# A local cross-attention kernel: third y buffer, key weights in two halves, q's weights scaled by GpSimd, new order of work

## The diff under test

y gets a third buffer, in the room of V's weights, and ScalarE may run three pairs ahead of GpSimd's additions. The key weights load in two halves with a semaphore each, x's first part is issued before q's weights, and q's weights are scaled by GpSimd and not by ScalarE. Of the five matmuls that only keep PE at work in its wait in the front (two wide, three narrow), one wide and one narrow stay. The second pair's q projection waits for the first tile's copy of q alone. The order on ScalarE, DVE, GpSimd and PE is changed.

```diff
+        y_copies = (y_sb[:, 0], y_sb[:, 1], wkv[:, :, D:2 * D])
-        in_k = sem("in_k")
+        in_k = [sem(f"in_k_{c}") for c in range(C)]
# SyncE, front
-            sp.dma_start(wkv[:, :, 0:D], wkv_t_tiles[:, :, 0:D]).then_inc(in_k, 16)
+            for c in range(C):
+                sp.dma_start(wkv[:, c, 0:D], wkv_t_tiles[:, c, 0:D]).then_inc(in_k[c], 16)
+            load_x_t(0)
             sp.dma_start(wq[:], wq_t.rearrange("(p c) n -> p c n", p=P)).then_inc(in_q, 16)
-            load_x_t(0)
             load_x_t(1)
# ScalarE
-            act.wait_ge(in_q, 16)
-            for c in range(C):
-                nc.scalar.activation(wq[:, c], wq[:, c], ACT.Copy, scale=gq[:, c]).then_inc(wq_ready, 1)
...
-                wait_for(act, finished, p - 1)
-                nc.scalar.activation(y_sb[:, p % 2], ps_qy[:], ACT.Copy).then_inc(y_copied, 1)
+                wait_for(act, finished, p - 2)
+                nc.scalar.activation(y_copies[p % 3], ps_qy[:], ACT.Copy).then_inc(y_copied, 1)
...
-            squares(0)
             round_rows(1, rescale, v_table, 0)
             nc.scalar.activation(scaled_v, centre[1], ACT.Copy, scale=rescale[:]).then_inc(scaled_v_ready, 1)
+            squares(0)
             weigh(1)
+            copy_q(3)
             squares(1)
-            copy_q(3)
+            fill_table(table, 1, v_table, 0, range(NEIGHBOURS))
             squares(2)
-            fill_table(table, 1, v_table, 0, range(NEIGHBOURS))
+            copy_q(4)
             weigh(2)
-            copy_q(4)
...
-            copy_turned(1)
             weigh(4)
             copy_y(0)
+            copy_turned(1)
+            copy_y(1)
             copy_turned(2)
             weigh(5)
-            copy_y(1)
+            copy_y(2)
             copy_turned(3)
-            copy_y(2)
# DVE: weigh_pair(p) moves ahead of invert_total(p + 1) and multiply_keys for p = 1, 3 and 4; the end:
             multiply_keys(7)
+            invert_total(6)
             sum_heads_last(0)
-            invert_total(6)
+            weigh_late(6, 0)
+            sum_weights_last(0)
             sum_heads_last(1)
-            sum_weights_last(0)
-            weigh_late(6, 0)
             invert_last(0)
             weigh_late(6, 1)
+            sum_weights_last(1)
             weigh_late(7, 0)
-            sum_weights_last(1)
+            invert_last(1)
             finish_fifth()
-            invert_last(1)
             weigh_late(7, 1)
# GpSimd
+            pool.wait_ge(in_cx_t[0], 16)
+            pool.wait_ge(in_cx_t[1], 16)
+            pool.wait_ge(in_q, 16)
+            for c in range(C):
+                nc.gpsimd.tensor_scalar(wq[:, c], wq[:, c], gq[:, c], None, ALU.mult).then_inc(wq_ready, 1)
             pool.wait_ge(key_centred, 1)
...
             sum_weights(0)
-            add_eps(0)
-            bound_total(0)
             pool.wait_ge(v_table["rounded"], 1)
             pool.wait_ge(scaled_v_ready, 1)
             nc.gpsimd.tensor_tensor(rows[:, 1], scaled_v, rows[:, 0].bitcast(F32), ALU.subtract).then_inc(v_table["split"], 1)
+            add_eps(0)
+            bound_total(0)
...
-            add_x(0)
             sum_two(4)
             normalise(5)
             sum_third(4)
-            add_eps(6)
-            add_x(1)
+            add_x(0)
             sum_weights(6)
             bound_total(6)
-            add_x(2)
             normalise(6)
-            add_eps(7)
+            add_x(1)
             bound_last(0)
             sum_two_late(0)
             normalise_last(0)
             sum_third_late(0)
+            bound_last(1)
             sum_two_late(1)
-            bound_last(1)
+            normalise_last(1)
             sum_third_late(1)
-            normalise_last(1)
+            add_x(2)
             add_x(3)
             add_x(4)
# PE
-            stay_awake(2)
-            stay_awake(3, HALF)
-            pe.wait_ge(in_k, 16)
+            stay_awake(1)
+            stay_awake(1, HALF)
             pe.wait_ge(cx_g_ready, C)
-            project_rows(cx_g, 0, k_table)
+            project_rows(cx_g, 0, k_table, in_k)
...
             pe.wait_ge(in_x_t[X_T_OF[0]], 16)
-            pe.wait_ge(wq_ready, C)
+            pe.wait_ge(wq_ready, 1)
             project_q_tile(0, 0, ps_qy[:, 0], range(0, 1))
             shift_rest(0, k_table, 0)
+            pe.wait_ge(wq_ready, C)
             project_q_tile(0, 0, ps_qy[:, 0], range(1, C)).then_inc(first_q_ready, 1)
# PE, project_q
-                pe.wait_ge(q_copied, p)
+                if p == 1:
+                    pe.wait_ge(first_q_copied, 1)
+                else:
+                    pe.wait_ge(q_copied, p)
# PE, order of the middle
             project_q(5)
+            pick_keys(4)
             pick_values(1)
-            pick_keys(4)
...
             pick_keys(5)
+            project_out(0, 7)
+            turn(1)
             pick_values(3)
-            turn(1)
-            project_out(0, 7)
+            project_out(1, 7)
+            pick_values(4)
             turn(2)
-            pick_values(4)
             pick_keys(6)
-            project_out(1, 7)
+            project_out(2, 7)
             turn(3)
-            project_out(2, 7)
+            pick_values(5)
             pick_keys(7)
-            pick_values(5)
             project_out(3, 7)
...
             turn_late(2)
+            turn_late(3)
             project_out_late(1)
-            turn_late(3)
             project_out_late(2)
```

More of the change, by code:

```diff
@@ L750, in _ @@
             sum_heads(3)
+            weigh_pair(1)
             invert_total(2)
-            weigh_pair(1)
             multiply_keys(4)
             weigh_pair(2)
+            sum_heads(4)
             invert_total(3)
-            sum_heads(4)
+            multiply_keys(5)
             weigh_pair(3)
-            multiply_keys(5)
+            invert_total(4)
             sum_heads(5)
-            invert_total(4)
+            weigh_pair(4)
             multiply_keys(6)
-            weigh_pair(4)
             invert_total(5)
@@ L872, in add_x @@
                 pool.wait_ge(y_copied, p + 1)
-                nc.gpsimd.tensor_tensor(xs[:, 2 * p:2 * p + 2], xs[:, 2 * p:2 * p + 2], y_sb[:, p % 2],
+                nc.gpsimd.tensor_tensor(xs[:, 2 * p:2 * p + 2], xs[:, 2 * p:2 * p + 2], y_copies[p % 3],
                                         ALU.add).then_inc(finished, 1)
@@ L916, in _ @@
             add_eps(1)
+            sum_weights(1)
             normalise(0)
-            sum_weights(1)
+            bound_total(1)
             add_eps(2)
-            bound_total(1)
             spot_keys(MIDDLE, T)
@@ L928, in _ @@
             add_eps(5)
+            sum_third(0)
+            add_eps(6)
             normalise(2)
-            sum_third(0)
             sum_weights(3)
@@ L934, in _ @@
             sum_third(1)
+            sum_two(2)
             normalise(3)
-            sum_two(2)
+            sum_weights(4)
+            add_eps(7)
+            bound_total(4)
             sum_third(2)
-            sum_weights(4)
+            normalise(4)
             sum_two(3)
-            bound_total(4)
             sum_third(3)
             sum_weights(5)
-            normalise(4)
             bound_total(5)
-            add_x(0)
             sum_two(4)
@@ L969, in _, with project_rows @@
         def _(pe):
-            def project_rows(columns, kv, steps):
+            def project_rows(columns, kv, steps, loaded=None):
                 for c in range(C):
+                    if loaded is not None:
+                        pe.wait_ge(loaded[c], 16)
                     last = nc.tensor.matmul(centre[kv], columns[:, c], wkv[:, c, kv * D:(kv + 1) * D],
```

## What the kernel has to compute

```python
q = split(rmsnorm(x_tokens, gamma_q) @ Wq.T)
kn = rmsnorm(ctx, gamma_kv)
k, v = split(kn @ Wk.T), split(kn @ Wv.T)
mask = abs(ctx_pos - ctx_index_per_token[:, :, None]) <= 1
scores = einsum('bhqd,bhkd->bhqk', q, k) / sqrt(hd)
w = where(mask, square(relu(scores)), 0.0)
denom = maximum(w.sum(-1, keepdims=True), EPS_DEN)
out = einsum('bhqk,bhkd->bhqd', w / denom, v)
return x_tokens + merge_heads(out) @ Wo.T
```

## The kernel as it stood

| | before |
|---|---|
| time, median of 3 | 61.82 us (61.57 to 61.83) |
| the profiled execution's own time / its span | 61.94 / 60.1 us |
| PE busy | 54.7 us (91%) |
| DVE busy | 49.0 us (82%) |
| GpSimd (POOL) busy | 42.0 us (70%) |
| ScalarE (ACT) busy | 30.4 us (51%) |
| chain that ended last | PE 46%, DVE 15%, issue 13%, POOL 7%, DMA 6%, ACT 6% |

### One profiled run, no edit

One profiled execution on the slowest core, in us unless ns is written; L12 is line 12 of the kernel. 1 busy time (PEld: TensorE's weight loads), 2 busy tenths in 40 slices (PEclk: granted clock), 3 DMA queues, 4 the chain that ended last, 5 costly groups with the idle time before them and its releaser, 6 DMA issues.

```text
span 60.1 us, 1031 instructions
## 1 busy us (share of the span) xinstructions
PE 54.7 (91%) x287; PEld 44.3 (74%) x287; DVE 49.0 (82%) x57; ACT 30.4 (51%) x90; POOL 42.0 (70%) x83
## 2 busy tenths in 40 slices
PE   3999998999999999999999988979999999999920
PEld 2764785968789868785988666868887987888800
DVE  3154345999999999999999999999999999959220
ACT  0853763052899998998831570371337245042200
POOL 4700145403069999999999999698999986999300
DMA  0499999999999810000000000000400513013793
GB/s 0 79 279 291 288 302 316 343 373 380 365 350 353 297 59 12 0 0 0 0 5 0 0 0 11 0 0 0 174 0 0 174 40 135 0 52 127 251 341 106
DMA packets 7254, 8.27 MB, mean 138 GB/s; under 512 B 704, under 2 KB 6096, under 8 KB 7248
## 3 DMA queue, kind: packets, MB, share of 16 engines
q1 hardware_dynamic: 6784, 7.90, 40.3%
q10 hardware_dynamic: 464, 0.31, 1.7%
HBM read 6.11 MB, written 2.10 MB: 136 GB/s over the span
## 4 chain that ended last, share of the span: by engine, by line
PE 46%; DVE 15%; issue 13%; POOL 7%; DMA 6%; ACT 6%; SPq 2%; DVEq 0%; POOLq 0%; ACTq 0%
PE ps_qy L1080 15%; PE ps_qy L1027 8%; DMA wq<-wq_t 6%; PE ps_k L1005 6%; DVE prod L652 6%; PE ps_k L1080 4%; PE ps_t L1063 4%; DVE score L668 4%; DVE wv L711 3%; PE ps_v L1005 2%; PE ps_v L1063 2%; POOL onehot L821 2%; PE ps_v L1080 2%; POOL total_b L856 2%; PE ps_t L1027 1%
## 5 line engine op out<-in xcount | busy, mean ns | idle before, releaser
L1027 PE MATMUL ps_qy<-wq,xt 128*128 128x256 f32 x60 | 14.7, 383 | 0.4 <-ACT q L474 0.2
L1027 PEld LDWEIGHTS ps_qy<-wq,xt 128*128 128x128 f32 x60 | 10.9, 190 | 2.4 <-issue 1.3
L711 DVE TENSOR_TENSOR wv<-ps_v,weight_n 128x1536 f32<-128x1536 f32 (+1 forms) x8 | 12.3, 1538 | 0.2
L668 DVE TENSOR_REDUCE score<-prod 128x96 f32<-128x1536 f32 x7 | 12.1, 1726 | 0.2
L652 DVE TENSOR_TENSOR prod<-ps_k,q 128x1536 f32<-128x1536 f32 x7 | 12.2, 1740 | 0.0
L1080 PE MATMUL ps_qy<-wo,o_t 128*128 128x256 f32 x48 | 11.5, 382 | 0.4 <-ACT y_sb L446 0.3
L1080 PEld LDWEIGHTS ps_qy<-wo,o_t 128*128 128x128 f32 x48 | 8.8, 190 | 1.9 <-issue 0.9
L1005 PE MATMUL ps_k<-table,onehot 128*128 128x512 f32 (+1 forms) x34 | 8.6, 373 | 0.3 <-DVE prod L652 0.3
L430 ACT ACTIVATE wkv<-xs 128x256 f32<-128x256 f32 x16 | 6.6, 413 | 0.3
L1005 PE MATMUL ps_v<-table,onehot 128*128 128x512 f32 (+1 forms) x28 | 6.6, 359 | 0.1
L1005 PEld LDWEIGHTS ps_k<-table,onehot 128*128 128x128 f32 x34 | 5.7, 189 | 1.3 <-issue 0.6
(11 more groups left out here) (91 smaller groups left out, 77.2 us busy)
## 6 DMA issues: line engine op xcount, KB each, us to landing
xs<-x SPq DMA_DIRECT2D x4, 512.0 KB, 9.9
xt<-x_t SPq DMA_DIRECT2D x3, 512.0 KB, 8.1
y<-xs SPq DMA_DIRECT2D x6, 256.0 KB, 2.1
wkv<-wkv_t SPq DMA_DIRECT2D x2, 256.0 KB, 5.9
xt<-x_t SPq DMA_DIRECT2D x2, 256.0 KB, 4.0
index_all<-index_row SPq DMA_DIRECT2D x1, 512.0 KB, 9.7
wq<-wq_t SPq DMA_DIRECT2D x1, 256.0 KB, 3.6
index_all<-index_row SPq DMA_DIRECT2D x1, 256.0 KB, 5.1
```

What stands on the lines that cost most here:

```text
L668: nc.vector.tensor_reduce(score[:, p % 2], prod[:, p % 2].rearrange("p (n d) -> p n d", d=HD), AX_X, ALU.add).then_inc(scored, 1)
L711: return nc.vector.tensor_tensor(wv[:, p % 2, at].rearrange("p (n d) -> p n d", d=HD), values_bank(p)[:, at].rearrange("p (n d) -> p n d", ...
L1027: last = nc.tensor.matmul(to, xt[:, c, at + a * P:at + (a + 1) * P], wq[:, c], start=c == 0, stop=c == C - 1)
```

## Forecast, written ahead of the run

The prediction took PE (busy 91%) and DVE as full from about 10 to 52 us, leaving front and tail to move; gains of 0.2 (front), 0.1 (middle) and 0.2 (tail) took 61.82 to 61.3 us, range 60.5 to 62.1.

## On the chip

Change in run time: +1.2%.

| | before | after |
|---|---|---|
| time, median of 7 runs each | 61.82 us | 62.85 us |
| ratio after / before | | 1.0125 (95% interval 1.0075 to 1.0176) |
| the profiled execution's own time / its span | 61.94 / 60.1 us | 64.38 / 62.6 us |
| PE busy | 54.7 us (91%) | 56.0 us (89%) |
| DVE busy | 49.0 us (82%) | 48.6 us (78%) |

The kernel became slower, by about 0.8 us (0.0125 of 61.82). The ratio goes by the undisturbed executions, four of the changed kernel's seven, which took 62.49 to 62.85 us; its median of 62.85 is that of all seven.

A forecast was written before the change was run, and what follows sets the result against it.

The forecast's parts named there:

- The front gains about 0.2 us: Front: key rows rounded some 0.7 us earlier, but GpSimd's second half of q's weights near 8.1 leaves about 0.2 us gain.
- The key rows are rounded 0.7 earlier: Front: with key weights in halves and ScalarE free of scaling, key rows rounded near 5.6 us instead of 6.34.
- Middle and DVE's part of the tail gain 0.3 us: Middle: 0.1 us from fewer waits; tail: 0.2 us of DVE's 0.67 wait for GpSimd's last weights comes through.
- The last stores are safe by little: Tail: GpSimd's three late x additions would end near 57.2 us, just before DVE's last sums, so stores are not delayed.
- The strongest way to slower, 62.3 us,: Front and tail: q's weights 0.5 us late, pipeline starts 0.4 late, last stores 0.2 later; slower by over 0.5%: chance 0.17.

## Review

### Why the prediction was wrong

| kernel | DVE's first multiply | to its last sum | to the span's end | ratio of times |
|---|---|---|---|---|
| before | 9.63 | 48.32 | 2.15 | 1 |
| new front alone | 10.03 | 48.30 | 2.17 | 1.0076 |
| changed kernel (profiled with the clock at half in the front) | 11.80 | 47.95 | 2.85 | 1.0125 |
| changed, q's weights loaded first | 9.79 | 47.85 | 2.86 | 0.9971 |
| the same, and the sixth pair's store ahead of the third's | 9.08 | 47.86 | 2.26 | 0.9874 |

The columns are, in us: the start of DVE's first multiply, from there to the end of its last sum, and from there to the end of the span, each from one profiled execution; the ratios are from the repeated times.

**The main cause is the place of q's weights in the load order, and the store order comes second.** x's first 256 KB stand before q's weights, which are issued 0.94 us later (2.79 against 1.85) and land at 6.73 instead of 5.49. GpSimd then needs 1.83 us to scale them, so that the first q projection waits, 1.32 us in the profiled execution, and with it all that DVE does. With those two loads swapped back, and nothing else, the changed kernel went from 1.0125 to 0.9971 of the time before, 0.95 us. The second cause is at the other end: SyncE issues stores in the order of its program, the third pair's addition now comes last on GpSimd, and the sixth pair's finished sum waits behind it for 1.87 us (52.62 to 54.49). With that store moved ahead too, the kernel fell to 0.9874, another 0.6 us. The new order behind the front is a gain of 0.4 to 0.5 us, and it was hidden by both. The store moved with the weights still late was not run.

Two steps of the prediction failed, the front and the stores:

- *The front gains about 0.2 us.* This failed: the front lost 0.4 to 0.5. The step put the landing of q's weights at 6.4 and GpSimd's halves at 7.3 and 8.1. They came at 6.73, 7.85 and 8.74 in the changed kernel. But the landing is not the whole of it: with the new front alone on the kernel before, the weights landed at 6.33 and the halves were done at 7.46 and 8.35, and the kernel still took 0.47 us longer. What the step had wrong is the wait. It set only the second half against PE's use of it (8.28 before), while with the key rows early PE stands waiting for the first half: the kernel before used that half from 7.33 on, the new front alone at 7.59 and the changed kernel at 7.99. An estimate of 7.3 for a half that was already in use at 7.33 was no ground for a gain.
- *The key rows are rounded 0.7 earlier.* Right (5.53 against 6.34), and worth nothing while q's weights are later: what came early had to wait for what came late. With the weights loaded first, and in an execution with a fast key projection, DVE's first multiply came at 9.08 instead of 9.63.
- *Middle and DVE's part of the tail gain 0.3 us.* Right in kind, and a little small: from DVE's first multiply to its last sum it took 47.9 instead of 48.3 us, 0.4 to 0.5 less, and the wait of 0.67 us for GpSimd's last weights is gone. Counted from its first multiply, DVE finished its last one 1.3 us earlier (43.80 against 45.09), and most of that did not come through because PE's output projections were still to be done, as the prediction said. The third buffer, the wait for the first copy of q and the new orders were not tried apart. The list of changes is not exact in one point: for the fourth pair, DVE's weighing now stands behind the multiplication by the keys of the sixth, where it stood ahead of it.
- *The last stores are safe by little.* This failed too: the sum put them at nothing, and they cost 0.7 us (2.15 to 2.85). Only the date of GpSimd's third late addition was compared with DVE's last sum. What was left out is the queue: one store that waited held back a finished one behind it, and 256 KB more fell into the last block, in which the DMA engines were full (0.98 to 1.00 of the time from 58 to 61 us). Moving that store ahead gave 0.6 of it back.
- *The strongest way to slower, 62.3 us,* named late q's weights and late stores, and both came. Its 0.4 for the late start is what the new front alone showed (9.63 to 10.03), although the weights were only 0.3 later than estimated and not 0.5; its 0.2 for the stores was 0.7. A chance of 0.17 was too little for two conditions that each stood 0.2 us or less from turning.

The sum without the fall of the clock: 0.4 to 0.5 for the front, less 0.4 to 0.5 for the middle, plus 0.7 for the end, is about 0.7; measured was 0.8.

The Trainium skill, "DMA: Bandwidth & Descriptors", section "Specifications", gives about 358 GB/s as the HBM limit of one core. The stores stay below it: with the engines full they ran at 334 to 343 GB/s, which suggests that at the end it is bytes that count. As a limit on all traffic this trace does not bear it out, since the loads of the changed kernel's front averaged 397 GB/s over one slice of 1.57 us. Stores over other queues were not tried.

### What to carry to other kernels

A load that an engine must still work on before PE can use it belongs ahead of one that PE takes as it is; and when work goes to a slower engine, ask first when that engine is free: with the weights loaded early, GpSimd with 1.83 us beat ScalarE with 0.90, which stood behind the key rows, by starting 1.4 us earlier. Date every piece that a wait is made of, and the first one above all. When an addition is moved back, look at the queue that stores its result: stores on one queue left in program order here (a sum done at 52.62 went out at 54.49), so a finished tile must not stand behind a waiting one. And where two terms of a sum each lie 0.2 us from a limit, weigh the case in which both cross it.

### What the runs showed of the hardware

Two things about PE's clock. In the profiled execution of the changed kernel PE stood still from 6.67 to 7.99 us, and the granted clock fell from 1.0 to 0.5 (1.2 GHz) in it; the two q matmuls behind took 1.19 us, where in the new front alone, at 1.0, they took 0.67. From the first of them to DVE's first multiply it took 3.81 us (7.99 to 11.80) instead of 2.44 (7.59 to 10.03). So the wait of 1.3 us brought 1.4 us more behind it. The Trainium skill, "TensorE: Matmul & The Clock Gate", Part 1, says that "the default state is throttled, and activity releases the throttle"; the rows agree in that the clock fell in a standstill.

The other is that the front is fast or slow in a way that the granted clock does not show. The run with q's weights first and the run with the store moved as well have the same front, but the four passes of the key projection took 1.90 us in one (4.50 to 6.40) and 1.06 in the other (4.43 to 5.49), with the granted clock at 1.00 in both, and DVE's first multiply came at 9.79 and 9.08. In the first of them the passes came 0.43 us apart, in the other 0.22 (four in 1.71 and in 0.90 us of the chain), as if PE ran at half its clock in one. All seven profiles with only two filling matmuls there, over whatever kernel, give 1.06, 1.06, 1.38, 1.53, 1.55, 1.83 and 1.90 us for this projection; the one profile of the kernel before gives 1.08, with a start 0.3 to 0.5 us later. The same section of the Trainium skill says that the point of transition differs from run to run; that would fit, but the granted clock of these runs neither shows nor refutes it.

The mean clock of an execution is no guide either: with q's weights first, three executions with a mean of 0.989 to 0.993 took 61.45 to 61.66 us and six with 1.000 took 61.85 to 62.28 (a seventh 65.63), so the lower mean went with the shorter time. In the profile with q's weights first and ScalarE scaling them (mean 0.994) the clock fell at 59.5 to 60.4 us, after PE's last matmul, and not in the front. What ties the two together is open. So a single profile dates a front to no better than 0.7 us here, and the repeated times have to decide. Whether the three filling matmuls that the change leaves out make the slow front more frequent was not tried and stays open.
